# Two openings of a fused transformer layer: row scores of the first attention step, output projection and norm of the first feed-forward block

## The diff under test

Attention step 0's 40 row-score units are issued in blocks 4 to 7 of the projections' stage, one behind nearly every unit, all through the bank `ps_mod`, with their maxima on VectorE; the loads of their query and key stacks are issued in block 3. To hold the stacks across the fence, they share one region of SBUF with the weights' staging tiles. The loop pass -1 of attention keeps only the small products that turn maxima and values into the tables of step 0. At the other end, the last attention step, which has no row scores of a next step, takes feed-forward step 0's output projection (behind blocks 2, 4, 6 and 8), residual, norm (blocks 9 and 10) and transposes (two behind block 11, two behind the loop), through the two row-score banks; x1, the normalised rows and the hidden parts lie in the same region of SBUF. The feed-forward opening starts with the load of the low half of the down weights and with the gate/up matmuls. The table of counts is kept in float16 rather than float32 (it holds whole numbers up to 1023).

```diff
+        keep("region", [P, 2 * GH * T], F32)
+        region_at = nc.sbuf_base - 2 * GH * T * 4
+
+        def region(name, at, shape, dt):
+
+            return nc.alloc_sbuf_tensor_at(name, [P] + shape, dt, offset=region_at + at * D * 4)
+
+        mx = keep("mx", [P, SHORT, GH], F32)
+        mx2 = keep("mx2", [P, SHORT, GH, 2], F32)
+        both = keep("both", [P, SHORT, GH], F32)
+        nbias = keep("nbias", [P, SHORT, NPART, GH], F32R)
+        lower = keep("lower", [P, HALF], BF16)
+        qstack = [region("qstack0", 0, [GH, T], F32R)]
+        kstack = [region("kstack0", 2 * GH, [GH, T], F32R)]
...
+        def row_scores(pe, bank, m, u):
+            i, heads, first, width, _, _ = UNITS[u]
+            if u in (0, EARLY):
+                for loaded in (q_loaded, k_loaded):
+                    pe.wait_ge(loaded[m % 2][u // EARLY], (m // 2 + 1) * 3 * DMA)
+            for a, h in enumerate(heads):
+                ins = pe.matmul(bank[:, a * width:(a + 1) * width], qstack[m % 2][0:STACK_K, h, i * P:(i + 1) * P],
+                                kstack[m % 2][0:STACK_K, h, first:first + width], start=True, stop=True)
+            ins.then_inc(s_done, 1)
...
-            w_raw = [sb(f"w_raw{s}", [P, KC, D], F32) for s in range(2)]
-            wmod = sb("wmod", [P, KC, 2 * D], F32)
+            w_raw = [region(f"w_raw{s}", s * KC, [KC, D], F32) for s in range(2)]
+            wmod = region("wmod", 2 * KC, [KC, 2 * D], F32)
...
+            ROWS_FROM, ROW_SLOTS = NB // 2, (NB - NB // 2) * UPB - 3
+
+            def rows_at(n, u):
+
+                at = (n - ROWS_FROM) * UPB + u
+                return range(NU * at // ROW_SLOTS, NU * (at + 1) // ROW_SLOTS) if 0 <= at < ROW_SLOTS else ()
...
+                        if (n, u) == (ROWS_FROM - 1, 0):
+
+                            for i in range(RING):
+                                sp.wait_ge(qk_stored[i], len(range(i, PER_B * QK, RING)) * 2 * DMA)
+                            sp.wait_ge(w_lo, WMAT + 1)
+                            for half in range(2):
+                                load_stack(sp, 0, QUERY, half)
+                        if (n, u) == (ROWS_FROM - 1, UPB - 2):
+                            sp.wait_ge(mod_psum, 4)
+                            for half in range(2):
+                                load_stack(sp, 0, KEY, half)
...
+                        for row in rows_at(n, u):
+                            if row == 0:
+                                pe.wait_ge(gate_done, 2)
+                            wait(pe, unit_read, row)
+                            row_scores(pe, ps_mod, 0, row)
...
+                        for row in rows_at(n, u - 1) if u else rows_at(n - 1, UPB - 1):
+                            if row == 0:
+                                dve.wait_ge(const_made, 3)
+                            maximum(dve, ps_mod, 0, row)
+                        if (n, u) == (NB - 1, UPB - 1):
+                            row_maxima(dve, 0, 0)
...
+        x1_first = region("x1_0", 0, [4, D], F32)
+        xhat = region("xhat2", 4, [4, D], F32)
+        h_part = [region(f"h2_part{s}", 8 + 4 * s, [KC, D], F32R) for s in range(2)]
...
+            FIRST_WO = {2: 0, 4: 1, 6: 2, 8: 3}
+            FIRST_NORM, FIRST_XHAT, FIRST_TURN = 9, 10, 11
...
+                def load_first_attn(a):
+                    wait(sp, first_filled, a)
+                    for s in range(2):
+                        sp.dma_start(first_attn[s][:].bitcast(F32), attnT_dram[s].rearrange("g p t -> p g t")[:, :, a * P:(a + 1) * P]).then_inc(first_attn_in, DMA)
...
+                    if n == STEPS - 1:
+
+
+                        sp.wait_ge(st_done, NST * n)
+                        sp.wait_ge(attn_stored[0], NG * 2 * DMA)
+                        load_first_attn(0)
+                        for a in range(4):
+                            sp.dma_start(x1_first[:, a, :], x_tok[a * P:(a + 1) * P, :]).then_inc(x_loaded[a], DMA)
+                        sp.dma_start(first_gate[:], gates_dram[:, 0, 0:1, :].rearrange("p a d -> p (a d)").broadcast_to([P, D])).then_inc(first_gate_in, DMA)
...
+                def first_project(a):
+                    pe.wait_ge(first_attn_in, (a + 1) * 2 * DMA)
+                    if a < 2:
+                        pe.wait_ge(unit_read, NU * STEPS)
+                    else:
+                        pe.wait_ge(first_freed, a - 1)
+                    terms = [(g, x, y) for g in range(NG) for x, y in ((0, 0), (0, 1), (1, 0))]
+                    for z, (g, x, y) in enumerate(terms):
+                        ins = pe.matmul(ps_s[a % 2][:], first_attn[x][:, g, :], woT[y][:, g, :], start=(z == 0), stop=(z == len(terms) - 1))
+                    ins.then_inc(first_filled, 1)
...
+                def first_turn(p):
+                    pe.wait_ge(xhat_done, 4)
+                    pe.wait_ge(first_freed, 4 + p - 1)
+                    for a in range(4):
+                        ins = pe.transpose(ps_s[p % 2][:, a * P:(a + 1) * P], xhat[:, a, TURNS[p] * P:(TURNS[p] + 1) * P], ident[:])
+                    ins.then_inc(first_filled, 1)
...
-                        units = list(UNITS_OF[blk]) if n < STEPS - 1 else []
+                        units = list(UNITS_OF[blk]) if 0 <= n < STEPS - 1 else []
...
+                        if n == STEPS - 1 and blk in FIRST_WO:
+                            first_project(FIRST_WO[blk])
+                        if n == STEPS - 1 and blk == FIRST_TURN:
+                            for p in range(2):
+                                first_turn(p)
...
+                for p in range(2, KC):
+                    first_turn(p)
...
+                for p in range(KC):
+                    act.wait_ge(h_full, p + 1)
+                    act.activation(h_part[0][:, TURNS[p], :], ps_s[p % 2][:], ACT.Copy).then_inc(h_hi, 1)
...
+                def first_residual(a):
+                    dve.wait_ge(first_filled, a + 1)
+                    dve.wait_ge(first_gate_in, DMA)
+                    wait(dve, x1_done, a)
+                    dve.tensor_tensor(first_yg[:], ps_s[a % 2][:], first_gate[:], ALU.mult).then_inc(first_freed, 1)
...
+                        if n == STEPS - 1 and blk in FIRST_WO:
+                            first_residual(FIRST_WO[blk])
+                        if n == STEPS - 1 and blk == FIRST_XHAT:
+                            for a in range(4):
+                                dve.wait_ge(rstd_done, 1)
+                                dve.tensor_scalar(xhat[:, a, :], x1_first[:, a, :], mv[:, a, 0:1], rstd[:, a:a + 1], ALU.subtract, ALU.mult).then_inc(xhat_done, 1)
...
+                for p in range(KC):
+                    first_hidden_full(p)
+                    if p % 2:
+                        first_hidden_low(p - 1)
+                        first_hidden_low(p)
...
-            OPENING = Units([("wo", a) for a in range(NT)] + TURN + [u for j in range(EARLY_J) for u in window_units(j, False)])
+            OPENING = Units([u for j in range(EARLY_J) for u in window_units(j, False)])
...
                 def opening():
-                    for a in range(2):
-                        load_attn(0, a)
-                        load_x(0, 0, a)
-                    load_gate(GA, 0, ga_loaded)
-                    for a in range(2, NT):
-                        load_x(0, 0, a)
                     for at in range(NIB):
                         load_weight_rows(sp, dnT[1], dnT_dram[1], at, dn_in[1])
-                    for a in range(2, NT):
-                        load_attn(0, a)
+                    load_gate(GA, 0, ga_loaded)
                     for a in range(2):
                         load_attn(1, a)
...
-                    for a in range(NT):
-                        project(span, 0, a)
-                    turn(span, 0)
...
-                    for a in range(NT):
-                        gated(span, 0, 0, a)
-                        residual(span, 0, 0, a)
-                        statistics(0, 0, a)
-                        aggregate(0, a)
-                    for a in range(NT):
-                        normalise(0, 0, a)
-                    hidden(span, 0, 0)
                     for j in range(EARLY_J):
```

More of the change, by code:

```diff
@@ L75, in adaln_block @@
     SHORT = QT // 2
+    STACK_Q, STACK_KEY = (0, 0, 1), (0, 1, 0)
+    STACK_K = 3 * DH
+    NPART = 2
     score_scale = float(T) ** -0.5
@@ new lines, in adaln_block @@
+        lower = keep("lower", [P, HALF], BF16)
+        qstack = [region("qstack0", 0, [GH, T], F32R)]
+        kstack = [region("kstack0", 2 * GH, [GH, T], F32R)]
+        q_loaded = [[sem(f"q_loaded{s}_{i}") for i in range(2)] for s in range(2)]
+        k_loaded = [[sem(f"k_loaded{s}_{i}") for i in range(2)] for s in range(2)]
+        s_done = sem("s_done")
+        unit_read = sem("unit_read")
+        nmax_self = sem("nmax_self")
+        nbias_done = sem("nbias_done")
+        UNITS = []
@@ new lines, in adaln_block, with load_stack @@
+        for i in range(QT):
```

(114 more changed lines are left out.)

99 lines of the change are left out of this document (40 added, 59 removed).

## What the kernel has to compute

```python
# x: 4 x 1024 x 512, 16 heads of 32; all float32
h = layernorm(x) * (1 + ca) + sa
q, k, v = h @ Wq, h @ Wk, h @ Wv
scores = einsum('bthd,bshd->bhts', q, k) * tril(ones)      # masked scores are 0, not -inf
attn = softmax(scores / T ** 0.5) @ v                      # T = 1024
x = x + ga * (attn @ Wo)
h = layernorm(x) * (1 + cb) + sb
gate, up = h @ w_gu.T                                      # fp4 weights, decoded; inner size 1408
y = (silu(gate) * up) @ w_down.T
x = x + gb * y / rms(y)
```

## Baseline

| | before |
|---|---|
| median of 3 runs | 1993.45 us (1986.07 to 1993.59) |
| profiled execution, own time | 1992.96 us |
| its span | 1991.2 us |
| TensorE (PE) busy | 1823.7 us (92%) |
| VectorE (DVE) busy | 1241.0 us (62%) |
| ScalarE (ACT) busy | 899.7 us (45%) |
| granted TensorE clock, mean of the span | 0.956 |
| granted clock, 360 to 410 us (end of the projections to attention step 0) | 0.50 |
| granted clock, 415 to 420 us | 1.00 |
| granted clock, 1172 to 1230 us (attention's end to the first gate/up matmul) | 0.65 |

### One profiled run, no edit

The page is one execution under the profiler, slowest core; times in us unless marked ns, Lnnn a source line. Parts: engine busy times, 40 slices in busy tenths (PEclk is TensorE's granted clock), DMA queues, the critical chain, the costliest instruction groups (busy, mean ns, idle before and its releaser), DMA issues. The chain is left out here.

```text
span 1991.2 us, 30530 instructions
## 1 busy us (share of the span) xinstructions
PE 1823.7 (92%) x9562; PEld 1179.2 (59%) x9562; DVE 1241.0 (62%) x2664; ACT 899.7 (45%) x1742; POOL 801.8 (40%) x724
## 2 busy tenths in 40 slices
PE   7999999699999999999999974989898989898986
PEld 6787878344444444444444433868686868686865
DVE  6646575667777777777777614575656565656664
ACT  3222333145555555555555532454444444444553
POOL 3100000223333333333333331666566656666765
PEclk9999999589999999999999987999999989999998
DMA  7464556724444445444444035102111111111000
GB/s 274 178 214 167 202 199 228 167 59 111 111 111 111 113 116 116 108 110 108 108 109 109 32 94 120 43 17 75 49 44 42 50 50 43 56 35 59 11 22 22
DMA packets 156190, 198.87 MB, mean 100 GB/s; under 512 B 14178, under 2 KB 80738, under 8 KB 155502
## 3 DMA queue, kind: packets, MB, share of 16 engines
q1 hardware_dynamic: 155502, 196.22, 35.0%
q10 hardware_dynamic: 512, 0.53, 0.1%
HBM read 117.52 MB, written 78.66 MB: 99 GB/s over the span
## 5 line engine op out<-in xcount | busy, mean ns | idle before, releaser
L1123 ACT ACTIVATE probsT<-ps_st 128x512 f32<-128x512 f32 (+3 forms) x768 | 347.8, 493 | 328.7 <-PE ps_st L993 284.4
L1542 PE MATMUL bank<-h_part,guT 128*128 128x512 f32 x1408 | 396.0, 404 | 32.9 <-ACT acc L1623 13.5
L1740 DVE SCALAR_TENSOR_TENSOR acc<-bank,gsc,acc 128x512 f32<-128x512 f32 x352 | 263.9, 750 | 205.2 <-ACT acc L1623 141.0
L1151 DVE CUSTOM_DVE_ANT_0 ps_s<-ps_s,lower 128x384 f32<-128x384 f32 (+3 forms) x512 | 246.3, 510 | 153.1 <-PE ps_s L1003 149.6
L1003 PE MATMUL ps_s<-kstack,qstack 96*128 96x512 f32 (+1 forms) x768 | 309.5, 436 | 31.7 <-DMA kstack<-k_hi 13.4
L1542 PEld LDWEIGHTS bank<-h_part,guT 128*128 128x128 f32 x1408 | 266.0, 192 | 113.0 <-DVE acc L1740 23.1
L1551 PE MATMUL ps_y<-dnT,act_part 128*128 128x512 f32 x1056 | 311.6, 408 | 17.4 <-POOL act_part L1469 9.1
L1003 PEld LDWEIGHTS ps_s<-kstack,qstack 96*128 96x128 f32 x768 | 142.6, 197 | 291.1 <-DVE mx L1151 115.6
L1476 POOL TENSOR_TENSOR acc<-acc,second 128x512 f32<-128x512 f32 x176 | 231.8, 1323 | 154.6 <-DVE acc L1740 152.5
L993 PE MATMUL ps_st<-qstack,kstack 98*128 98x512 f32 (+2 forms) x768 | 267.0, 365 | 4.2 <-ACT probsT L1123 4.2
L1551 PEld LDWEIGHTS ps_y<-dnT,act_part 128*128 128x128 f32 x1056 | 203.0, 194 | 71.9 <-POOL act_part L1469 12.6
(11 more groups left out here) (137 smaller groups left out, 1986.8 us busy)
## 6 DMA issues: line engine op xcount, KB each, us to landing
qstack<-q_hi SPq DMA_DIRECT2D x64, 256.0 KB, 4.4
kstack<-k_hi SPq DMA_DIRECT2D x64, 256.0 KB, 5.9
xh<-in_L_attn_x_dram SPq DMA_DIRECT2D x32, 256.0 KB, 4.4
q_hi<-qk_out SPq DMA_DIRECT2D x32, 256.0 KB, 2.0
q_lo<-qk_out SPq DMA_DIRECT2D x32, 256.0 KB, 2.4
k_hi<-qk_out SPq DMA_DIRECT2D x32, 256.0 KB, 2.0
k_lo<-qk_out SPq DMA_DIRECT2D x32, 256.0 KB, 2.3
v_rows<-v_out SPq DMA_DIRECT2D x32, 256.0 KB, 2.0
```

What stands on the lines that cost most here:

```text
L1123: act.activation(probsT[blk % RING][:, h, at:HALF], ps_st[u % RING][:, at:HALF], ACT.Exp).then_inc(exp_done, 1)
L1151: ins = dve.tensor_tensor_reduce(row, row, lower[:, HALF - valid:HALF], 1.0, 0.0 if i < QT - 1 else LOWEST, ALU.mult, ALU.max, accum_out=to)
L1542: ins = pe.matmul(span.bank(unit)[:], guT[:, g, o:o + P], h_part[y][:, g, :], start=(y == 0), stop=(y == 1))
L1740: dve.scalar_tensor_tensor(out=a, in0=span.bank(unit)[:], scalar=gsc[:, o:o + 1], in1=a, op0=ALU.mult, op1=ALU.add).then_inc(dve_freed, 1)
```

## Measured

Faster: a run takes 1.5% less time than it did.

| | before | changed |
|---|---|---|
| median | 1993.52 us (4 runs, 1986.07 to 1993.80) | 1960.9 us (4 runs, 1957.78 to 1962.79) |
| ratio to before | | 0.9846, 95% interval 0.9822 to 0.9870 |
| a second series, 5 rounds | 1992.63 us (9 runs) | 1958.78 us, ratio 0.9841, interval 0.9815 to 0.9868 |
| span of the profiled execution | 1991.2 us | 1960.9 us |
| granted TensorE clock, mean | 0.956 | 0.963 |

A forecast was written before the change was run, and what follows sets the result against it. The prediction took the kernel as bound by TensorE's queue, with two stretches of little work at half clock. Net 10 us from the first opening and 25 us from the second made 35 us: 1958 us, range 1942 to 1975.

The forecast's parts named there:

- the first opening: Last projection to step 0's transposed scores, 49 us: 27 us sooner, less 10 us matmuls and 7 us stalls, net 10 us gained.
- the second opening: Attention's last product to first gate/up matmul: 58 us shrink to some 15, 43 us gained, net 25 us after costs.
- The transposed scores: Start of attention step 0: estimated 22 us behind the last projection, 27 us sooner than before.
- The moved row scores: Projections' stage: 32 matmuls of 512 columns and 16 of 256 enter where TensorE has no gap, costing 10 us.
- stalls: Projections' stage: the single bank makes each row unit wait for the maximum before it, 7 us.
- The closing chain of the last step: Between attention's last product and the first gate/up matmul: about 10 us remain, some 15 us with fence and clock's recovery.
- the clock's recovery: Second opening: counted with the closing chain and the fence in the some 15 us that remain of 58.
- The last attention step: Grows by four projections (48 matmuls, 12 us), the transposes, and about 4 us of waits for VectorE and ScalarE.
- The wait of the last two transposes: Last attention step: the last two wait about 4 us for VectorE and ScalarE ahead of the last products.
- The first down product: Feed-forward opening: the down weights' load can only start behind the fence, so it may wait 4 us.

## Afterwards

### Why the prediction was right

Measured were 1960.9 us where 1958 us had been forecast, 33 us gained for 35 (30 us between the two profiles). The main cause is what it named: two stretches in which TensorE had little to do at a granted clock of 0.55 and 0.65 were shortened, the one between the projections and the first transposed scores (the first opening) from 48.9 to 22.8 us, the one between attention's last product and the first gate/up matmul (the second opening) from 58.0 to 9.7 us, and what was moved cost less than that in the places where it went. With the row scores of attention's first step moved, and nothing else, the kernel took 1973.75 us; with the first feed-forward block's output projection and norm moved, and nothing else, it took 1969.58 us; the kernel before took 1993.58 us beside them. Term by term:

- The transposed scores were forecast 22 us behind the last projection; 22.8 us were measured. What is left there is the fence, the tables, one maxima transpose with its store (the scores wait for it last) and the value tables, at a granted clock of 0.57.
- The moved row scores were forecast to add 10 us of matmuls to the projections' stage, and 7 us of stalls because all of them pass through one PSUM bank. The stage ended 11.9 us later. Between the 16th and the last of ScalarE's 32 copies of V out of PSUM, the half of the stage that takes the row scores, it is 147.5 us in both profiles without them there and 159.2 us in all five with them, so 11.7 us. The matmuls were sized rightly. The stalls were mis-sized: TensorE waited 1.5 us for the maxima, not 7. Between two groups of row scores stand 12 projection matmuls (3 us), in which VectorE reads the bank.
- A net 10 us for the first opening therefore was 14 us by the trace, and 18 us (14 to 22) by the time of that half alone.
- From the second opening 43 us of 58 were to go; 48.2 us went. The closing chain of the last step, the fence and the clock's recovery had been put at 15 us; chain and fence took 9.7 us together. The recovery falls into the gate/up matmuls behind, whose first 24 took 7.7 us in place of 6.1 us at the rate of the projections.
- The last attention step was forecast to take four output projections (12 us), the transposes, and 4 us in which the last two transposes wait for VectorE and ScalarE, some 18 us with 2 us for the transposes. It grew by 26.3 us, and by 22 us in the profiles of two kernels with the same last step. This is the step that missed. The wait of the last two transposes was 1.9 us. But the forecast took each projection's input as there in time, and it was not: the load of the second part sat in SyncE's queue behind a store that waits for GpSimd, was issued at 1138.95 us, and TensorE stood idle for 5.4 us, then ran its 12 matmuls in 5.1 us. With that one load ahead of the store the wait was gone, the 12 matmuls took 2.9 us, and the last step was 8.5 us shorter. That kernel took 1952.23 us, where the same kernel without the edit took 1958.78 us in another series (ratios to before of 0.9792 and 0.9841, with intervals that just touch). The 4 us between 22 and 26 are a fall of the clock at the step's start that some profiles have and others have not.
- The first down product was forecast to wait 4 us for the down weights; 4.9 us were measured. With the load split, its first three chunks ahead, the first down product came 12.4 and not 18.1 us behind the first gate/up matmul, and the kernel took 1953.99 us.

The prediction's own sum for the second opening does not come out: 43 us, less 12 for the projections, 2 for the transposes (an estimate, as it gave no number; they took 2.8 us), 4 for their waits and 4 for the down weights, are 21 us, and it wrote 25. Its terms as they stand give 31 us in all, 1962 or 1963 us. By the trace the second opening gave 17 us, and 21 us in the profile of that half alone (22 us, 18 to 26, by the time of it), the first gave 14 rather than 10. So the misses have opposite signs, and the terms come to 31 us where the two traces lie 30 us apart. That this is so near, and that the written 35 us lie within 2 us of the 33 by the medians with a slip of 4 us in them, is luck in part: the stalls were sized too dear, what is left of the second stretch too, and the last step too cheap.

The clock is where the waits cost twice. The granted clock was 1.00 from 1135 to 1140 us, and 0.64 and 0.67 in the next two windows of 5 us, around the end of the 5.4 us wait, so part of each ran at 1.2 GHz; from 1150 us on it was 1.00 again. With the wait removed it stayed at 1.00 there. The page "TensorE: Matmul & The Clock Gate" of the Trainium skill says under "Part 1: The HAM clock gate" that the low rate is the default and activity releases the throttle. The trace agrees: the clock fell in the gap and came back under work.

### What to carry to other kernels

- An opening in which a stage's first inputs are made is worth looking at as a stretch of its own: at 92% busy over the span, stretches of 49 and 58 us in which TensorE did little, at a granted clock of 0.55 and 0.65, stood here in two places. Work moved from there into a stage in which TensorE is full cost its matmuls (11.7 us) and still won, as it had stood on the path with all its waits.
- When loads are moved into a stage that already runs, read the queue that issues them, not only the engine that uses them: a load behind a store inherits the store's wait, and here the order of one load was worth 8.5 us of the last step by the traces.
- A load that begins together with its first user can be cut so that the first piece is small. Here the first product that needed it then came 5.7 us sooner.

### What the runs showed of the hardware

- The granted clock stayed at 0.50 from about 360 to 414 us in the kernel before, although TensorE was recorded busy for 4.1 to 4.7 of each 5 us from 365 to 395 us. There its matmuls alternated with VectorE's maxima; the clock rose only when the transposed scores and products, which begin at 400 us, filled the queue. A window of that stretch, of the kernel before:

```profile
370.00:375.00 5.00, 4.74 (x7) 1.86 (x7) 4.48 (x13) 0.00 (x0) 0.00 (x0) 0.50 1.13 240
```

- The busy time there is not a measure of work: 4.74 us stand for 7 matmuls. In the changed kernel, where the transposed scores start at 386 us, the clock was at 0.84, 0.50 and 0.93 in the windows of 5 us from 390 us on, and at 1.00 behind them.
- Kernels with the same instructions in the last step differed in its length by 4 us (57.7 and 57.8, against 61.8 and 62.1 us), and the longer ones are those in which the clock fell at its start. A term of a few microseconds should be compared between profiles that have the same clock there.
